# Second attention of a 16-batch network: when the stacks of queries and keys are loaded, and whose queue loads the context

### Which function is being tuned?

```python
B, S, D, H = 16, 256, 256, 16          # x and ctx_1024: (16, 256, 256) float32
x = x + xattn(layernorm(x), ctx, ctx)             # softmax over keys, masked
x = x + channel_mix(layernorm(x))
def _L1_xattn_ref(query, key, value, ...):        # the stage of the change
    q = split_heads(query @ Wq.T + bq)            # (16, 16, 256, 16)
    k = split_heads(key @ Wk.T + bk)
    v = split_heads(value @ Wv.T + bv)
    scores = einsum('bhqd,bhkd->bhqk', q, k) / sqrt(16)
    probs = softmax(scores, axis=1)
    attn = einsum('bhqk,bhkd->bhqd', probs, v)
    return combined(attn) @ Wo.T + bo
x = x + _L1_xattn_ref(layernorm(x), ctx, ctx, ...)
x = x + experts(layernorm(x))
```

### What was edited?

SyncE no longer loads contexts of batches 2 and later, nor waits for `v_ready`. Between writing the parts of the keys and those of the queries of batch b it waits for the last scores of batch b - 2 (`s_ps`), which read the same buffer of stacks, and then issues the stacks. ScalarE waits for `v_ready` and issues the context loads from its own queue, after it has normalized the rows of a batch.

```diff
+        def load(eng, b, par):
+            eng.dma_start(ctxT[:, par, :, :], d["ctxT"][:, bass.ds(b * S, S)].rearrange("(c p) n -> p c n", p=P))\
+                .then_inc(ctx_in[par], 16)
+
         @block.sync
...
-            load(0, 0)
-            load(1, 1)
-            def keep_stacks(b, par, more):
+            for b in range(2):
+                load(sp, b, b)
+            def keep_stacks(b, par):
 
                 k.write(sp, b, par)
+                if not isinstance(b, int) or b >= 2:
+                    sp.wait_ge(s_ps, N * (b - 1))
                 q.write(sp, b, par)
-                sp.wait_ge(v_ready, b)
-                if more:
-                    load(b + 1, 1 - par)
                 k.stack(sp, b, par)
                 q.stack(sp, b, par)
...
                 if b == 0:
                     step_v(0, 0)
+                    act.wait_ge(v_ready, 1)
+                    load(act, 2, 0)
             normalize(2)
...
                 if ahead and not (isinstance(b, int) and b + 3 >= B):
                     normalize(b + 3)
+                    act.wait_ge(v_ready, b + 2)
+                    load(act, b + 3, 1 - par)
```

More of the change, by code:

```diff
@@ L960, in _ @@
                 sp.dma_start(buf[:, :, :], d[w].rearrange("(c p) n -> p c n", p=P)).then_inc(w_in, 16)
-            def load(b, par):
-                sp.dma_start(ctxT[:, par, :, :], d["ctxT"][:, bass.ds(b * S, S)].rearrange("(c p) n -> p c n", p=P))\
-                    .then_inc(ctx_in[par], 16)
             def save_x(b):
@@ L987, in _ @@
             q.stack(sp, 0, 0)
-            keep_stacks(1, 1, True)
-            keep_stacks(2, 0, True)
+            keep_stacks(1, 1)
+            keep_stacks(2, 0)
             with sp.Fori(3, B - 2, 2) as b:
                 for i in range(2):
-                    keep_stacks(b + i, 1 - i, True)
+                    keep_stacks(b + i, 1 - i)
                     save_x(b + i - 3)
-            keep_stacks(B - 1, 1, False)
+            keep_stacks(B - 1, 1)
             for b in range(B - 4, B):
```

### What does the profiler show before the change?

One profiled execution on the slowest core, in us unless ns is written; L12 is line 12 of the kernel. 1 busy time (PEld: TensorE's weight loads), 2 busy tenths in 40 slices (PEclk: granted clock), 3 DMA queues, 4 the chain that ended last, 5 costly groups with the idle time before them and its releaser, 6 DMA issues. The chain is left out here.

```text
span 1748.8 us, 37776 instructions
## 1 busy us (share of the span) xinstructions
PE 1476.1 (84%) x13155; PEld 1210.5 (69%) x13246; DVE 1226.3 (70%) x2335; ACT 887.7 (51%) x1879; POOL 1048.0 (60%) x785
## 2 busy tenths in 40 slices
PE   3799999999977865888887877684699999999996
PEld 2577677777656654565565655383599999999996
DVE  3477877777866871988988889649655556565653
ACT  1566666666643324655555554220155556555553
POOL 3776766667414530766766667500377777777774
PEclk9899999999988996999999999856799999999998
DMA  6646565555500014343443434094377777777784
GB/s 211 169 134 193 158 173 159 167 173 153 155 25 30 0 34 108 95 109 100 109 112 98 107 98 103 20 358 153 99 209 212 216 211 212 221 202 222 204 222 113
DMA packets 113211, 255.58 MB, mean 146 GB/s; under 512 B 12480, under 2 KB 72128, under 8 KB 106880
## 3 DMA queue, kind: packets, MB, share of 16 engines
q1 hardware_dynamic: 72432, 151.31, 29.5%
q0 software_dynamic: 37440, 102.26, 21.6%
q10 hardware_dynamic: 3280, 1.25, 0.3%
HBM read 193.70 MB, written 61.08 MB: 146 GB/s over the span
## 5 line engine op out<-in xcount | busy, mean ns | idle before, releaser
L1113 POOL TENSOR_TENSOR c_pr<-c_ex,c_rden 128x1024 f32<-128x1024 f32 x128 | 254.2, 1988 | 158.2 <-DVE c_rden L1166 146.0
L1940 PE MATMUL e_ps_y<-e_w_high,e_hT 128*128 128x256 f32 x1248 | 231.7, 285 | 10.7 <-DMA e_w_low<-weights_low,low_at 10.5
L1924 PE MATMUL e_ps_h<-e_rowsT,e_w_high 128*128 128x256 f32 x1248 | 239.1, 284 | 1.6 <-DMA e_w_low<-weights_low,low_at 1.6
L336 ACT ACTIVATE a_pr<-a_ps_s,a_nmx 128x256 f32<-128x256 f32 x512 | 202.6, 493 | 57.0 <-DVE a_nmx L475 56.8
L1757 ACT ACTIVATE e_h<-e_ps_h,e_b_now 128x256 f32<-128x256 f32 x312 | 129.6, 466 | 168.8 <-PE e_ps_h L1924 152.5
L1147 DVE TENSOR_REDUCE c_mxb<-c_ps_s 128x64 bf16<-128x1024 f32 x128 | 152.3, 1191 | 75.9 <-PE c_ps_s L1267 72.7
L1924 PEld LDWEIGHTS e_ps_h<-e_rowsT,e_w_high 128*128 128x128 f32 x1248 | 201.3, 193 | 2.0 <-issue 2.0
L1940 PEld LDWEIGHTS e_ps_y<-e_w_high,e_hT 128*128 128x128 f32 x1248 | 191.0, 189 | 14.6 <-issue 14.1
L1815 POOL DMA_INDIRECT e_w_low<-weights_low,low_at x156 | 163.1, 1046 | 61.6 <-issue 36.6
L1027 ACT ACTIVATE c_ex<-c_ps_s 128x1024 f32<-128x1024 f32 x128 | 131.6, 1028 | 120.6 <-PE c_ps_s L1276 120.5
L1861 DVE TENSOR_TENSOR e_hT<-e_h,e_hT 128x512 fp32r<-128x512 f32 x156 | 108.3, 695 | 111.9 <-ACT e_hT L1765 111.1
(11 more groups left out here) (222 smaller groups left out, 3327.7 us busy)
## 6 DMA issues: line engine op xcount, KB each, us to landing
a_w_whole<-in_w SPq DMA_DIRECT2D x16, 1024.0 KB, 7.4
weights_low<-a_w_low SPq DMA_DIRECT2D x16, 1024.0 KB, 5.5
w<-in_w SPq DMA_DIRECT2D x8, 2048.0 KB, 22.6
k_parts<-a_k_parts SPq DMA_DIRECT2D x16, 384.0 KB, 2.6
q_parts<-a_q_parts SPq DMA_DIRECT2D x16, 384.0 KB, 4.6
a_k_stacked<-k_parts SPq DMA_DIRECT2D x16, 384.0 KB
a_q_stacked<-q_parts SPq DMA_DIRECT2D x16, 384.0 KB, 4.7
k_parts<-c_k_parts SPq DMA_DIRECT2D x16, 384.0 KB, 3.4
```

The source lines that it names most:

```text
L336: last = act.activation(pr[:, par, QT * i + t, :], ps_s[:, par, i, t, :], ACT.Exp, bias=nmx[:, par, QT * i + t:QT * i + t + 1], scale=-1.0)
L1113: pool.tensor_tensor(pr[:, i, :, qs].rearrange("p h q -> p q h"), ex[:, i % 2, qs, :], rden[:, (2 * i + u) % DENS, :].unsqueeze(2).to_broa ...
L1924: last = pe.matmul(ps_h[:, f, :], w1_pair((w_high, w_low)[a], p)[:, c, P * (f % 2):P * (f % 2 + 1)], rowsT[b][:, c, :], start=c == 0 and ( ...
L1940: last = pe.matmul(ps_y[:, t, :], hT[a][:, p % 2, i, P * t:P * (t + 1)], w2_pair((w_high, w_low)[b], p)[:, i, :], start=p == 0 and t == 0 ...
```

### How fast was the old version?

| | us |
|---|---|
| median of 3 runs (lowest, highest) | 1752.55 (1750.56, 1755.87) |
| profiled execution, its own time | 1750.59 |
| span of the profiled execution | 1748.8 |
| busy in the span: PE / DVE / ACT / POOL | 1476.1 / 1226.3 / 887.7 / 1048.0 |
| first scores L1267: PE idle before them, and of it until a stack had landed | 67.5, 45.3 |
| mean granted clock | 0.931 of full speed |

### What was predicted before the run?

TensorE's wait for stacks, some 38 us, was the whole prize, limited by VectorE to some 25 us a batch. 1752.5 - 32 (gain) + 5 (ScalarE's issue) gave about 1725 us, range 1710 to 1744.

### Faster or slower?

Slower: a run takes 3.2% more time than it did.

| | before | after |
|---|---|---|
| median of 4 runs (lowest, highest), us | 1751.55 (1748.72, 1755.87) | 1809.04 (1806.35, 1810.27) |
| span of the profiled execution, us | 1748.8 | 1806.4 |
| mean granted clock | 0.931 | 0.917 |

The ratio is 1.032, 95% interval 1.030 to 1.035: the kernel became 57 us slower.

The account below looks back on a forecast made before the run.

Parts of the forecast that it names:

- That the stacks would start earlier and their wait go: Second attention: stacks start near 903.2, about 6 us earlier, so TensorE's 2.7 us wait before a batch's first scores goes.
- That this is worth about 2.3 us a batch, 32 us in all: Second attention: gain from the removed wait for stacks, 2.3 us a batch, 32 us for 14 batches.
- The 22.6 us of VectorE's work: Second attention: VectorE is busy 22.6 of 26.3 us, so a batch can fall to some 25 us.
- That the context's bytes no longer stand ahead of the stacks: Second attention's DMAs: with the change the context load's bytes no longer precede the stacks; no separate size given.
- The named way to no gain: Stacks' landing, a slow tail sharing engines with writes and context load, lands 2.5 us later after its start: 1757 us.
- That ScalarE's issue costs up to 5 us: ScalarE issues a 0.38 us DMA ahead of the first exponential; at 13 loads at most 5 us.

### Why was the prediction wrong?

**The main cause.** The kernel lost 57 us because the context load, which used to be issued 0.5 us ahead of the stacks, is issued 2.2 us behind them, onto DMA engines that have by then a backlog of their packets. It lands in 15.4 us instead of 2.8. The projection of the keys wants it 10 us after its issue, so TensorE, in order, stands 5.5 us in each batch, and the scores and VectorE behind it with it. It is shown from three sides. With the early stacks kept and the context loads left out (later batches computed with the first two contexts), the kernel took 1712.8 us, where the kernel before took 1747.6. With the same loads and bytes, but stacks spread over all engines by DMAs of 16 partitions, it took 1709.8 us and the load landed in 6.9 us. And with the stacks at their old place, moving nothing but the load from beside them to 3.6 us behind them took the kernel from 1742.3 to 1840.1 us (the kernel before took 1747.6 beside the one and 1751.2 beside the other).

**That the stacks would start earlier and their wait go: right.** They start 2.6 us after the parts are written instead of 9.5 us, and of the waits for stacks only that of the start of the stage is left.

**That this is worth about 2.3 us a batch, 32 us in all: right as a part.** Without context loads the gain was 35 us. The batch came down from 27.4 to 24.5 us, by 2.9, as VectorE's work lets one expect: it is then busy 308.84 of 330 us. The 22.6 us of VectorE's work that the prediction went by came from a window of 26.33 us, 1.0 us short of that batch; over the whole 27.36 us it is 23.6 us, so a batch could not fall far below 24.

**That the context's bytes no longer stand ahead of the stacks: here the step failed.** It was booked as a small gain of the stacks; the other side, that the stacks now stand ahead of the context, was left out of the sum. The context has a deadline too: in the changed kernel TensorE was ready for its projection at 926.92 - 5.57 = 921.35, 10.1 us after the issue at 911.27. The load could not be put ahead of the early stacks either, as it waits for the values: their copy ended at 911.11, and the stacks had begun at 909.08. The landing of 2.8 us was a property of its place in the order, not of the load, and it was carried over unasked. The profile before had the warning in it: the DMA view gave 17.1 us for a plain save of 256 KB that was issued just behind the stacks, against 2.8 us for the load of the same size just ahead of them:

```profile
c_ctxT<-in_ctxT SPq DMA_DIRECT2D x1, 256.0 KB, 2.8
...
out<-x_rows SPq DMA_DIRECT2D x1, 256.0 KB, 17.1
```

**The named way to no gain: the right place, the wrong victim.** The prediction named one way in which the change might gain nothing. It saw that a slow tail of the stacks shares its engines with the context load, but let it delay the stacks, for 1757 us, and not the load.

**That ScalarE's issue costs up to 5 us: not seen.** With the stacks at their old place and only the load moved to ScalarE, the kernel took 0.4% less than before. The kernel with all loads on ScalarE's queue and spread stacks took 1709.8 us, no more than the 1712.8 us of the one without loads. In the changed kernel ScalarE issued the load 0.3 us after it began to normalize, beside its own work.

**Why the backlog is so long.** A stack of 96 partitions is loaded by DMAs of 48, 32 and 16 partitions, whose outer dimension in DRAM is 3, 2 and 16. By the Trainium skill, DMA: Bandwidth & Descriptors, section "Why a DMA increments its semaphore by 16 and not by 1", a DMA of this kind runs on the largest number of engines up to 16 that divides the slowest dimension of both its sides, the lowest-numbered ones; that would be 3, 2 and 16 engines here. By that rule the two busiest engines get 16 + 16 + 1 packets of 8 KB for the keys and as many for the queries, 66 in all; in the trace before, such a packet took 0.31 us in the tail, which makes an estimate of 66 x 0.31 = 20.5 us. The traces agree in the main: before the change the 192 packets of 8 KB of a batch moved between 911.0 and 928.9 us, 17.8 us, somewhat less than the estimate; from 919 to 928.9 us the mean busy share was 18.2% of 16 engines, 2.9 engines; and DMAs of 16 partitions took the tail away. That the stacks were used 20.4 us after their issue is nearer to the estimate by luck, as 1.8 us of it pass before the first of these packets. The context load fits too: of its 256 packets and 16 semaphore writes, 223 had gone by 919 us in the changed kernel, and the other 49 took until 926.4 us, near the 3 of 16 that stand behind the three busy engines.

**Why another queue did not help.** The load was issued by ScalarE in the changed kernel and by SyncE behind the same early stacks in another, and landed in 15.4 us, issued 2.2 us behind the first stack, and in 17.7 us, issued 3.5 us behind it. With late stacks and ScalarE's queue, 3.6 us behind the first stack, it landed in 14.0 us. At nearly the same place in the order the separate queue so bought 3.7 us, and not the 12.6 us that were lost. The Trainium skill, DMA: Bandwidth & Descriptors, section "Issuing engines are not separate DMA queues", says that DMAs started by any engine run on the same 16 DMA engines and interleave; the landings agree.

### What carries over to other kernels?

A change that lets one transfer start earlier changes what all others stand behind. List for each transfer of the stage when it is issued, behind which backlog, and when it is first wanted; a short landing read in the profile holds only for its place in the order. And where the DMA row shows one or two tenths for many microseconds, a few engines are working off narrow DMAs: spread these first, as here it was worth some 95 us on the changed kernel (from 57 us above the kernel before to 38 us below it) and made the late load harmless. What spread stacks alone would give in the kernel before, with its order kept, no run shows.

### What did the runs show of the hardware?

A load of 256 KB took 2.8 us to land when issued 0.04 us behind the first of six DMAs, 15.4 us when issued 2.2 us behind it, and 14.0 us when issued 3.6 us behind it: the whole jump lies between 0.04 and 2.2 us, and where in it no run shows. A part of it is a later start: the load's first packet moved 1.1 us after the issue in the first case and 3.8 us after it in the second, and with spread stacks still 3.7 us after it, which leaves 3.2 of the 6.9 us for the rest. Putting it in packets of 2 KB instead of 1 KB took its landing from 15.4 to 12.2 us. A wait of TensorE costs more than its length: the projection behind the 5.57 us wait took 3.41 us for its eight matmuls at a granted clock of 0.58, against 1.99 us at 1.00 for the same ones before the change, where no wait came first. Behind the waits of 8.97 and 7.31 us it took 3.78 us at 0.50, the lower of the two levels, 1.2 GHz. The mean granted clock over 770 to 1100 us was 0.90 in the changed kernel and 0.97 without the context loads.
